# Reordering loads, scores, casts and gathers across the stages of a retention and expert layer

**Profile.** The page is one execution under the profiler, slowest core; times in us unless marked ns, Lnnn a source line. Parts: engine busy times, 40 slices in busy tenths (PEclk is TensorE's granted clock), DMA queues, the critical chain, the costliest instruction groups (busy, mean ns, idle before and its releaser), DMA issues.

```text
span 1456.4 us, 23220 instructions; the slowest of 8 cores (1423.9 to 1456.4 us)
## 1 busy us (share of the span) xinstructions
PE 1258.4 (86%) x7907; PEld 631.0 (43%) x7907; DVE 852.1 (59%) x1348; ACT 409.9 (28%) x468; POOL 328.3 (23%) x537
## 2 busy tenths in 40 slices
PE   0669999999998999999999688998978897998873
PEld 0335555555554545454544343444434443444221
DVE  0548888888887887788787636522212212222697
ACT  0212222222222334344434231122222322232122
POOL 0201111111110222212221400103334434342232
PEclk9989999999999999999999888999899989999997
DMA  9988988989764287567755891258577459563896
GB/s 185 205 195 109 154 149 144 160 145 157 144 131 58 67 121 115 114 131 115 120 99 103 120 176 31 91 205 301 174 242 263 145 182 335 168 215 110 276 326 263
DMA packets 56097, 238.28 MB, mean 164 GB/s; under 512 B 13791, under 2 KB 22367, under 8 KB 50736
## 3 DMA queue, kind: packets, MB, share of 16 engines
q0 software_dynamic: 29552, 153.19, 53.3%
q1 hardware_dynamic: 24128, 75.22, 15.6%
q10 hardware_dynamic: 2304, 8.39, 1.4%
HBM read 360.56 MB, written 96.47 MB: 314 GB/s over the span
## 4 chain that ended last, share of the span: by engine, by line
PE 59%; DMA 17%; DVE 10%; issue 5%; SPq 5%; POOL 2%; ACT 1%; DVEq 0%; POOLq 0%; ACTq 0%
PE pS L516 15%; DMA wring<-wxbf,widx 9%; PE pA L516 7%; PE pB L516 7%; PE pS L733 4%; PE pT L511 3%; DMA ws<-wshr 3%; DMA xtile<-x_pre 3%; PE pS L679 3%; PE pO L516 2%; DMA yb<-ysc 2%; PE pKT L516 2%; PE pA L733 2%; PE pB L733 2%; PE pO L754 2%
## 5 line engine op out<-in xcount | busy, mean ns | idle before, releaser
L390 POOL TENSOR_SCALAR ve<-mv 128x1 f32<-128x1 f32 x112 | 36.2, 323 | 727.4 <-DVE mv L920 727.2
L516 PE MATMUL pS<-wvT,xlnfm 128*128 128x512 bf16 x848 | 194.0, 382 | 0.0
L516 PEld LDWEIGHTS pS<-wvT,xlnfm 128*128 128x128 bf16 x848 | 81.4, 99 | 89.3 <-issue 3.0
L516 PE MATMUL pA<-wkT,xlnfm 128*128 128x512 bf16 x424 | 101.7, 383 | 1.4 <-ACT xlnfm L799 1.4
L516 PE MATMUL pB<-wkT,xlnfm 128*128 128x512 bf16 x424 | 100.2, 379 | 0.0
L733 PE MATMUL pS<-wring,XgT 128*128 128x512 bf16 x384 | 97.4, 399 | 0.0
L488 POOL DMA_INDIRECT ysc<-Yb,ydst x48 | 48.3, 1006 | 201.7 <-DVE Yb L1201 190.8
L917 DVE BATCH_NORM_STATS2 bnb<-xtile 128x6 f32<-128x512 f32 x80 | 55.1, 689 | 56.9 <-DMA vdec_sb<-vdec 39.4
L792 ACT ACTIVATE xln_bf<-xtile,nmr,rstd 128x1024 bf16<-128x1024 f32 x64 | 78.8, 1233 | 12.0 <-POOL nmr L395 12.0
L1208 DVE TENSOR_TENSOR htm<-pB,h 128x512 bf16<-128x512 f32 x24 | 16.6, 692 | 109.3 <-PE pB L733 109.3
L459 POOL DMA_INDIRECT wring<-wxbf,widx x48 | 48.7, 1014 | 127.0 <-DVE tokx L1193 75.7
(11 more groups left out here) (328 smaller groups left out, 2429.4 us busy)
## 6 DMA issues: line engine op xcount, KB each, us to landing
wxbf<-wexp POOLq DMA_DIRECT2D x16, 3072.0 KB, 31.2
xtile<-x_pre SPq DMA_DIRECT2D x48, 512.0 KB, 15.0
xtile<-x_own SPq DMA_DIRECT2D x16, 512.0 KB, 4.0
xscr<-xtile SPq DMA_DIRECT2D x16, 512.0 KB, 14.2
uring<-xscr SPq DMA_DIRECT2D x16, 512.0 KB, 22.6
ya<-ysc SPq DMA_DIRECT2D x16, 512.0 KB, 22.0
yb<-ysc SPq DMA_DIRECT2D x16, 512.0 KB, 23.1
out<-obuf ACTq DMA_DIRECT2D x16, 512.0 KB, 8.3
```

Of the source, the lines that this page charges most:

```text
L516: last = pe.matmul(bank, xf[:, ch * 128:(ch + 1) * 128], wT[wname][:, ch, hf * 512:(hf + 1) * 512], start=(ch == 0), stop=(ch == 7))
```

**Timings so far.**

| | us |
|---|---|
| median of 3 runs | 1470.13 (1462.07 to 1511.96) |
| the profiled execution | 1457.93 |
| its span on the slowest core | 1456.4 |
| TensorE busy | 1258.4 (86%) |
| VectorE busy | 852.1 (59%) |
| ScalarE busy | 409.9 (28%) |
| GpSimd busy | 328.3 (23%) |

**Computes.**

```python
# layer: x = x + LN(attn(LN(x)));  x = x + LN(ffn(LN(x)));  x is (2, 8192, 1024) f32
q, k, v = x @ wq.T, x @ wk.T, x @ wv.T            # 16 heads of 64; q and k get RoPE
retention = einsum('bhsd,bhtd->bhst', q, k) / sqrt(Dh) * decay_matrix   # causal, gamma per head
out = einsum('bhst,bhtd->bhsd', retention, v)
attn = out * silu(x @ wg.T) @ wo.T
# ffn: 16 experts, top 2 of the 2 best of 4 groups, INTER 512, and 2 shared experts
h = silu(x @ We1 + be1) * (x @ We3 + be3);  yo = h @ We2 + be2
y = sum over the chosen experts of weight * yo
z = silu(x @ ws1 + bs1) * (x @ ws3 + bs3) @ ws2 + bs2
ffn = y + z
```

**Patch.**

- SyncE loads x tile 0, the identity and the first 8 of 48 rows of the prefix tables first; x tiles 3 to 5 wait for wk, and the rest of the tables and the constants wait for wv. wk and wv are loaded by halves of their columns. VectorE no longer waits for the tables before the first layer norms.
- wq, wg and wo are cast at prefix tiles 4, 6 and 10. Seven experts are cast in the prefix, nine in the own stage.
- On TensorE, K of prefix tile i comes before V of tile i-2, with four buffers for k_pre and xlnfm.
- In the own stage the first scores go between the halves of wg and the second ones ahead of the state product and the values. VectorE takes two masks before the residual and two after it, and the state update last. GpSimd makes g_bf before the third reciprocal root.
- The routed stage has 47 tiles, and the gather of weights is issued ahead of the scatter of the same step.
- u tiles have 14 buffers; six more are loaded when the last four routed tiles begin.

```diff
+OWN_CASTS = (0, 2, 4, 5, 7, 9, 11, 12, 14)
+NJ = NRT - 1
...
 # SyncE
-            for i in range(3):
+            sp.dma_start(out=xtile[:, 0, :], in_=x_pre_t[:, 0, :]).then_inc(s_x[0], 16)
+            ... ident, cos_pre, sin_pre, vdec of tiles 0:8
+            for i in range(1, 3):
                 sp.dma_start(out=xtile[:, i, :], in_=x_pre_t[:, i, :]).then_inc(s_x[i], 16)
-            ... ident, cos_pre, sin_pre, vdec of all tiles
+            sp.wait_ge(s_wh["wk"][1], 16)
             for i in range(3, XR):
                 sp.dma_start(out=xtile[:, i, :], in_=x_pre_t[:, i, :]).then_inc(s_x[i], 16)
+            sp.wait_ge(s_wh["wv"][1], 16)
+            ... cos_pre, sin_pre, vdec of tiles 8:NPT
...
+            sp.wait_ge(s_y, 2 * (NRT - LANES + 1))
+            for t in range(4, 10):
+                u_load(t)
...
-                if 2 <= t and t + 2 < NT:
-                    u_load(t + 2)
+                if 2 <= t and t + 8 < NT:
+                    u_load(t + 8)
...
 # GpSimd
-            for n in ("wq", "wg", "wo"):
-                wload(n)
...
-                if i % 5 == 3 and 3 < i < 45:
-                    expert_cast((i - 8) // 5)
+                if i in (4, 6, 10):
+                    wload({4: "wq", 6: "wg", 10: "wo"}[i])
+                if i % 5 == 2 and 10 < i < 45:
+                    expert_cast((i - 12) // 5)
...
-            for j in range(NRT):
+            for j in range(NJ):
                 k = tile_at(j)
+                if j + 4 < NJ:
+                    pool.wait_ge(s_y, 2 * (j + 1))
+                    pool.wait_ge(s_wg[j % LANES], 16 * (j // LANES + 1))
+                    weights(j + 4)
                 pool.wait_ge(s_ye0, j + 1)
                 pool.wait_ge(s_ye1, j + 1)
                 ... the scatter of tile j
-                if j + 4 < NRT:
-                    ... weights(j + 4), as above
...
 # TensorE
             pre_T(0)
-            for i in range(NPT):
-                ... K(i), pre_T(i + 1), pre_S(i - 1), V(i)
+            pre_T(1)
+            for i in range(NPT + 2):
+                if i < NPT:
+                    pre_K(i)
+                if i + 2 <= NPT:
+                    pre_T(i + 2)
+                if i >= 3:
+                    pre_S(i - 3)
+                if i >= 2:
+                    pre_V(i - 2)
             pre_S(NPT - 1)
...
                     half("wg", xf, bank_pair(t, 4)[hf], hf).then_inc(s_og, 1)
+                    if hf == 0:
+                        attend(t, 0)
...
-                attend(t)
+                attend(t, 1)
```

More of the change, by code:

```diff
@@ L125, in build_nc @@
     vdec_sb = A.alloc("vdec_sb", [128, NPT, H], F32)
-    k_pre = A.alloc("k_pre", [128, 2, D], BF16)
+    k_pre = A.alloc("k_pre", [128, 4, D], BF16)
+    xf_more = A.alloc("xf_more", [128, 2, D], BF16)
     v_pre = A.alloc("v_pre", [128, 2, D], BF16)
@@ L220, in build_nc, with u_at @@
     Yb = nc.alloc_sbuf_tensor_at("Yb", [128, 4, D], F32, offset=at(Xln2_fm))
-    uring = nc.alloc_sbuf_tensor_at("uring", [128, 8, D], F32, offset=at(Xln2_fm))
-    A.off = ffn_base
+    u_buf = [nc.alloc_sbuf_tensor_at("u_a", [128, 4, D], F32, offset=at(Xln2_fm) + 16384),
+             nc.alloc_sbuf_tensor_at("u_b", [128, 6, D], F32, offset=at(wring[0])),
+             nc.alloc_sbuf_tensor_at("u_c", [128, 4, D], F32, offset=at(Xln2_fm))]
+    A.off = at(wring[1])
     ya = A.alloc("ya", [128, YR, D], F32)
     yb = A.alloc("yb", [128, YR, D], F32)
+    assert A.off <= at(Xg)
+    A.off = at(wring[3])
     acc = A.alloc("acc", [128, 2, D], F32)
     obuf = A.alloc("obuf", [128, 3, D], F32)
-    assert A.off <= at(Xg)
+    assert A.off <= at(wring[3]) + 2 * WROW
+    def u_at(t):
+        n = t % 14
+        if n < 4:
+            return u_buf[0][:, n, :]
+        return u_buf[1][:, n - 4, :] if n < 10 else u_buf[2][:, n - 10, :]
     pT = nc.alloc_psum_tensor("pT", [128, 8, 128], BF16)
@@ L260, in build_nc, with xf_pre @@
     PT = (pT, pQT)
+    def xf_pre(i):
+        return xlnfm[:, i % 4, :] if i % 4 < 2 else xf_more[:, i % 4 - 2, :]
     PR = (pO[:, :], pKT_f)
@@ L274, in build_nc @@
         s_ident, s_const, s_pre = sem("ld_ident"), sem("ld_const"), sem("ld_pretables")
-        s_w = {n: sem(f"w_{n}") for n in WNAMES}
+        s_w = {n: sem(f"w_{n}") for n in ("wq", "wg", "wo")}
+        s_wh = {n: (sem(f"w_{n}_half0"), sem(f"w_{n}_half1")) for n in ("wk", "wv")}
+        s_pre2 = sem("ld_pretables2")
         s_gw, s_castb = sem("w_gate"), sem("cast_be2")
@@ L309, in build_nc @@
         s_z, s_zr, s_acc, s_yl = sem("z_mm"), sem("z_read"), sem("acc_ready"), tuple(sem(f"ld_y{i}") for i in range(YR))
-        s_ul = tuple(sem(f"ld_u{i}") for i in range(8))
+        s_ul = tuple(sem(f"ld_u{i}") for i in range(14))
         s_bn4, s_var4, s_nmr4, s_ap4 = sem("ln4_bn"), sem("ln4_var"), sem("ln4_nmr"), sem("ln4_applied")
@@ L317, in _ @@
         def _(sp):
-            for i in range(3):
+            sp.dma_start(out=xtile[:, 0, :], in_=x_pre_t[:, 0, :]).then_inc(s_x[0], 16)
+            sp.dma_start(out=ident[:, :], in_=ident_in[:, :]).then_inc(s_ident, 16)
+            sp.dma_start(out=cos_pre_sb[:, 0:8, :], in_=cos_pre_h[:, 0:8, :]).then_inc(s_pre, 16)
+            sp.dma_start(out=sin_pre_sb[:, 0:8, :], in_=sin_pre_h[:, 0:8, :]).then_inc(s_pre, 16)
+            sp.dma_start(out=vdec_sb[:, 0:8, :], in_=vdec_h[:, 0:8, :]).then_inc(s_pre, 16)
+            for i in range(1, 3):
                 sp.dma_start(out=xtile[:, i, :], in_=x_pre_t[:, i, :]).then_inc(s_x[i], 16)
[L320 to L323, removed]
+            sp.wait_ge(s_wh["wk"][1], 16)
             for i in range(3, XR):
                 sp.dma_start(out=xtile[:, i, :], in_=x_pre_t[:, i, :]).then_inc(s_x[i], 16)
+            sp.wait_ge(s_wh["wv"][1], 16)
+            sp.dma_start(out=cos_pre_sb[:, 8:NPT, :], in_=cos_pre_h[:, 8:NPT, :]).then_inc(s_pre2, 16)
+            sp.dma_start(out=sin_pre_sb[:, 8:NPT, :], in_=sin_pre_h[:, 8:NPT, :]).then_inc(s_pre2, 16)
+            sp.dma_start(out=vdec_sb[:, 8:NPT, :], in_=vdec_h[:, 8:NPT, :]).then_inc(s_pre2, 16)
             sp.dma_start(out=cos_own_sb[:, :, :], in_=cos_own[:, :, :]).then_inc(s_const, 16)
@@ L361, in u_load @@
             def u_load(t):
-                if t >= 8:
-                    sp.wait_ge(s_out, t - 7)
-                sp.dma_start(out=uring[:, (t + 4) % 8, :], in_=xscr_t[:, t, :]).then_inc(s_ul[t % 8], 16)
+                if t >= 14:
+                    sp.wait_ge(s_out, t - 13)
+                sp.dma_start(out=u_at(t), in_=xscr_t[:, t, :]).then_inc(s_ul[t % 14], 16)
             sp.wait_ge(s_su3, 32)
@@ L368, in _ @@
                 u_load(t)
+            sp.wait_ge(s_y, 2 * (NRT - LANES + 1))
+            for t in range(4, 10):
+                u_load(t)
             for r in range(4):
-                sp.wait_ge(s_ysc[r], 16 * len(range(r, NRT, 4)))
+                sp.wait_ge(s_ysc[r], 16 * len(range(r, NJ, 4)))
             for t in range(NT):
@@ L404, in _, with shared_piece @@
             wx3 = wxbf.rearrange("r (c d) -> r c d", d=D)
+            def shared_piece(c):
+                cs = slice(c * 256, (c + 1) * 256)
+                pool.dma_start(out=ws1[:, :, cs], in_=wshr[:, 0:8, cs]).then_inc(s_ws13[c], 16)
+                pool.dma_start(out=ws3[:, :, cs], in_=wshr[:, 8:16, cs]).then_inc(s_ws13[c], 16)
             def expert_cast(e):
                 pool.dma_start(out=wx3[e * 128:(e + 1) * 128, :, :], in_=wexp[e * 128:(e + 1) * 128, :, :]).then_inc(s_xc, 16)
-            wload("wk")
-            wload("wv")
+            for n in ("wk", "wv"):
+                for hf in range(2):
+                    cs = slice(hf * 512, (hf + 1) * 512)
+                    pool.dma_start(out=wT[n][:, :, cs], in_=w_in[n][:, :, cs]).then_inc(s_wh[n][hf], 16)
             pool.wait_ge(s_set, 3)
@@ L430, in _ @@
                     rsqrt(4 + (t - 1) % 2, s_nmr2)
[L431 to L436, removed]
                 if t == NT - 1:
@@ L439, in _ @@
                     pool.wait_ge(s_ok, 2 * NT)
[L440 to L446, removed]
+                    shared_piece(0)
+                    shared_piece(1)
                 if t < NT:
@@ L453, in _ @@
                                        dco_sb[:, t, :][:, :, None].broadcast_to([128, H, DH]), ALU.mult).then_inc(s_gbf, 1)
+                if t > 0:
+                    pool.wait_ge(s_var3, t)
+                    if t > 2:
+                        pool.wait_ge(s_x2, t - 2)
+                    rsqrt(6 + (t - 1) % 2, s_nmr3)
+                if t in OWN_CASTS:
+                    expert_cast(7 + OWN_CASTS.index(t))
+                if t == NT - 1:
+                    shared_piece(2)
+                    shared_piece(3)
+                if t == NT:
+                    pool.wait_ge(s_ov, 2 * NT)
+                    pool.dma_start(out=ws2[:, :, :], in_=wshr[:, 16:24, :]).then_inc(s_ws2, 16)
             off = bass.IndirectOffsetOnAxis
@@ L490, in _ @@
```

(96 more changed lines are left out.)

**Predicted.** The prediction took the four stages to be bound by different things; gains of 16, 14, 6 plus 8, and 6 us sum to 50, counted as 43 from the profiled 1457.93 us: 1415 us, range 1392 to 1440.

**Effect.** Change in run time: -0.48%.

The changed kernel takes 1456.70 us (median of 20 runs), the kernel before 1463.97 us (20 runs): a ratio of 0.9952, 95% interval 0.9935 to 0.9969. (Some executions fall into a slower state, in which the cores of one die show a lower granted clock; the ratios here leave them out.) That is 7 us faster, a sixth of the 43 us that were counted.

The account below looks back on a forecast made before the run.

Parts of the forecast that it names:

- the 43 us that were counted: Whole kernel: stage gains summing to 50 us, cut to 43 because gains in series seldom all arrive.
- costs little, since DMA is at 0.65: Own-token stage: the ninth expert cast placed there was claimed to cost little; no size in us was given.
- The forecast of 14 us for scores between the halves of wg: Own-token stage: scores there hide the first masks, g_bf waits less; half of 27 us TensorE idle time, 14 us, gained.
- the seventh x tile land near 80 us: Start of the prefix: with tables, constants and some casts later, this tile lands near 80 us, gaining about 16 us.
- put at nothing in its steady part and as a help at the start: Prefix: K two tiles ahead brings nothing while TensorE is busy, 200 to 400 us, but lets K run while wv loads.
- 6 us for one tile fewer: Routed stage: 48 tiles take about 350 us, so one fewer saves some 6 us.
- 8 for issuing the gather of weights ahead of the scatter: Routed stage: each weight gather starts one eviction and one scatter issue earlier, 8 us gained.
- The end is DMA at a full share: End of the kernel: bound by DMA at 330 GB/s; six u tiles, 3.1 MB, moved ahead of it gain 6 us.

**Why the prediction was wrong.**

It foretold 1415 us, and 1456.7 were measured. **The main cause is that two parts of the change, put at little or no cost in the forecast, took away most of what the others brought: the nine casts in the own stage, four of which lie in two pairs at adjacent tiles, and the prefix order with K two tiles ahead of V. With the casts at every second tile and the old prefix order put back, everything else as changed, the kernel took 1423.8 us, 0.9709 of the kernel before (0.9689 to 0.9729).** In that kernel the mean span of the cores is 43.3 us below that of the kernel before, just what was counted; but that agreement is in part luck, since the prefix gave 10.2 us (16 foretold), the own stage 10.6 (14), the routed stage 24.0 (14), and the end lost 1.3 (6 to be gained). Point by point:

1. The forecast let a ninth cast go into the own stage because it "costs little, since DMA is at 0.65". This is the step that failed there. A share of 0.65 over 100 us says nothing of the moment. The two pairs (tiles 4 and 5, 11 and 12) held back the store of the normalised tile to HBM, up to 44.5 us on the slowest core where it takes 2.0 at the least. Until it has landed ScalarE may not write the next tile into the same buffer, and TensorE's next transposes wait for ScalarE's next copy, mT: TensorE stood 20.4 us in the longest of these waits. The own stage took 368.9 us instead of 360.5 (means of the cores). With the casts at every second tile alone it took 349.7 us and the kernel 1441.5; with a second buffer for that tile and the pairs kept, 354.1 and 1449.2. So the wait for the store is the mechanism of most of it (14.8 of 19.2 us); the rest stayed behind the first pair, where the spill of the residual, a second store, was late as well. Whether pairs would also stall the old order of the own stage was not tried.

2. The forecast of 14 us for scores between the halves of wg came out nearly right, under that loss and in part by luck: without the pairs the stage went from 360.5 to 349.7 us, by about 11. Of these 6.7 come from the thirteen middle tiles, 0.5 us each (a tile mostly takes 23.7 us instead of 23.9 and 24.3), and 4.2 from the first and the last step, of which the forecast said nothing. The mechanism holds by half: before, TensorE waited 28.0 us for masks from 440 to 860 us on the slowest core; with the casts apart it waits 3.0, but 18.0 for kT, at most 1.7 at a time. That is the copy by ScalarE that the scores read, so the new place of the scores is a little too early. The scores, the masks and g_bf were not tried one by one.

3. The forecast had the seventh x tile land near 80 us and the prefix gain about 16 us by it. That was too high, and the new order of the prefix, put at nothing in its steady part and as a help at the start, was the step that failed. The tile landed at 84.4 us instead of 93.5 (means of the cores), 9.1 earlier, and yet the prefix ended 8.0 us later (446.9 us instead of 438.9). With the old order on TensorE and VectorE and the new loads it ended at 430.1 us, 8.8 better than before, which is nearly what the tile gained. So the loads were worth 9 us and the order cost 17. In either order K gets no further than five tiles until this x tile is there, because VectorE takes its moments ahead of the work that frees the room for the next K and V; VectorE stood 21.5 us for it and TensorE 20.9. The new order had then done V of two tiles where the old one had done four. What was owed was worked off at the end: from the last k_pre to the last v_pre it took 12.0 us instead of 2.4, which is 9.6 of the 17. Another 2.3 are the later sixth tile, and 5.0 were lost between (mean of the cores), in pauses of TensorE on four of the cores whose cause is open. The other account of the late tile, the 27 us in which SyncE issues constants, is worth part of it: with these behind the x tiles the prefix ended at 438.9 us, but the tile, issued 24.7 us earlier, took 24.05 us to land instead of 6.11.

4. The forecast of the routed stage, 6 us for one tile fewer and 8 for issuing the gather of weights ahead of the scatter, was right in mechanism and too small in size. One tile fewer brought 5.3 us (341.8 us instead of 347.1, with the gather left behind the scatter), near the 6. The earlier gather brought 22: with the gather behind the scatter again the stage took 341.8 us instead of 319.6, and the kernel 1478.7. The start earlier by an eviction of 0.69 us and a scatter issue of 1.01 counts at every gather that a tile waits for, and so does the wait for the eviction to begin: the idle time of TensorE between the first and the last Yb write fell from 41.0 to 25.8 us (mean of the cores), and it is 41.2 with the gather put back. That is 15.4 of the 22. The other 6.8 us are TensorE's busy time, 293.8 instead of 300.6: the mean granted clock of that stretch is 0.972 of 2.4 GHz instead of 0.947, so with fewer waits less of it ran at the lower level of 1.2 GHz. The forecast had no term for this.

5. "The end is DMA at a full share" read one column of its row and passed over another. In the stretch from 1380 to 1420 us VectorE was busy 36.05 of 40 us before, and 37.28 after. The chains run through VectorE's sums in steps of one period, before:

```profile
1437.82 1.41 DVE acc L1225 x2
...
1443.48 1.41 DVE acc L1225 x2
```

and after:

```profile
1369.62 1.41 DVE acc L1293 x2
1375.28 1.41 DVE acc L1293 x2
```

5.66 us each, 16 of which are 91 us of the 97.0 from the first summed tile to the end. Moving 3.1 MB ahead of it changed the whole stretch from 109.6 to 109.9 us (means of the cores). Few of VectorE's waits were for these loads: from the first sum to the end it took 97.8 us instead of 100.6. And these 2.8 us were lost again ahead of the first sum, which came 12.1 us after the last Yb write instead of 8.9; on the slowest cores the last scatter landed in 6.50 us instead of 2.10.

**What to carry to other kernels.**

Before large transfers are moved, look for the small store that someone waits for, and ask how long it lies when two of them are in flight; a mean DMA share does not tell, and the spacing of the transfers matters as well as their number (the two were not tried apart here). In engines that work in program order, a lag between two steps, such as V two tiles behind K, leaves less done when all of them stop for the same late input, and what is owed has to be worked off at the end. When a step with its inputs at hand does not run, look for what holds its output room, and in whose order that stands behind the late input. A load that a ring of buffers waits for goes ahead of everything else on its issuing engine (with the constants moved behind the x tiles the prefix ended 8.0 us earlier).

**What the runs showed of the hardware.**

A store of 256 KB issued by SyncE landed in 2.0 us when it was alone and in 44.5 us behind two casts of GpSimd, 3,072 KB each as written and 30.9 and 32.7 us from issue to landing, though the two engines issue on different queues. The packets of that trace show why. A cast moves packets of 32,768 bytes, which took a median of 4.6 us each while the store lay there, and the store has 128 packets of 2,048 bytes. From 581 to 594 us, beside the first cast, the store's packets began by sixteens, one group about every 4 us with sixteen of the cast's, 64 in all; in the gap between the casts 62 began within 3 us; the last two began at 605 and 610 us, among the second cast's. The Trainium skill ("DMA: Bandwidth & Descriptors", section "Queues, rings and completion order") says that each DMA engine goes round the queues that have work, one packet at a time. This trace agrees: with packets a sixteenth of the size, the store gets a small share of the bytes for as long as a cast moves.

Four of the eight cores lost about 9 us between the sixth k_pre and the last (core 6: 336.7 us, against 328.3 on core 5 and 327.6 on core 5 of the kernel before). So it is, by 3 to 12 us, in every run with the new order of the prefix. On core 6 TensorE paused inside a group of matmuls with nothing that the profile shows to wait for:

```profile
311.83 3.86 PE L553 MATMUL pS<-wvT,xlnfm 128*128 128x512 bf16 x10 [3.16 <-issue]
```

With the old order of the prefix all eight cores took 327.6 us or so (mean 327.7). Each of the three longest pauses of core 6 (1.46, 1.76 and 3.16 us) ended 2.4 to 2.7 us after a packet of 16,384 bytes on the instruction queue began. That would fit instructions that came late, but what the pauses are was not settled.
